# A kernel of a graph layer, a mixing layer and routed experts: sums over 25 keys in its first sort, read across rows in place of trees of additions

## The edit

`found`, which is keys by columns, is read by a view with the keys as the innermost axis, and one `tensor_reduce` along that axis gives the sum of 13 or 12 rows. The reduce of the first 13 keys writes `pos`; that of the other 12 writes `lo`, which is free there, and one addition adds it to `pos`. Neighbours in the sum lie one row of `found` apart: 56 elements in the first piece, 336 in the second, 4 bytes each. What comes before (L1109) and behind is as it was.

```diff
                     for q, key in enumerate(keys):
                         v.go(stt(found[:, q, :], upto_here[:, key, :], shift[:, key:key + 1], is_key[:, key, :], ALU.add, ALU.mult))
                     v.join()
-                    left = len(keys)
-                    while left > 1:
-                        keep = (left + 1) // 2
-                        v(tt(found[:, 0:left - keep, :], found[:, 0:left - keep, :], found[:, keep:left, :], ALU.add))
-                        left = keep
+                    by_place = found[:, 0:len(keys), :].rearrange("p k c -> p c k")
                     if keys[0] == 0:
-                        v(cp(pos[:, here], found[:, 0, :]))
+                        v(red(pos[:, here], by_place, AX.X, ALU.add))
                     else:
-                        v(tt(pos[:, here], pos[:, here], found[:, 0, :], ALU.add))
+                        v(red(lo[:, here], by_place, AX.X, ALU.add))
+                        v(tt(pos[:, here], pos[:, here], lo[:, here], ALU.add))
```

## What the kernel has to compute

```python
xn = layernorm(x)                                   # x: 3125 x 256
# graph layer: 50000 edges (src, dst, weight)
support = xn @ hamilton(weight)
agg = segment_sum(edge_weight[:, None] * support[dst], src, 3125)
gnn = tanh(batchnorm(agg) * gamma + beta)
# mixing layer: linear attention over 8 heads, then an MLP of 1024 hidden
x = x + gnn + mix(xn)
# expert layer: 32768 edges of a graph attention give each node its gates,
# top 2 of 4 experts, each 256 -> 512 -> 256 with gelu
x = x + experts(layernorm(x), gates)
```

## The kernel as it stood

| | before |
|---|---|
| median of three runs | 1659.23 us |
| the profiled execution: its own time, its span | 1658.19 us, 1656.4 us |
| PE busy | 1256.0 us (76%) |
| DVE busy | 1150.9 us (69%), 3598 instructions |
| POOL busy | 1120.6 us (68%) |
| ACT busy | 493.5 us (30%) |
| chain that ended last, by engine | PE 57%; DVE 21%; DMA 8%; issue 5%; ACT 5%; POOL 3% |

### One profiled run, no edit

How to read it: one execution, slowest core, us unless ns; L and a number is a source line. 1 busy time by engine, 2 the same in 40 slices (tenths; PEclk the granted TensorE clock), 3 DMA queues, 4 the chain that set the end, 5 groups by cost and what they waited for, 6 DMA issues and landing times.

```text
span 1656.4 us, 19276 instructions
## 1 busy us (share of the span) xinstructions
PE 1256.0 (76%) x4676; PEld 787.4 (48%) x4676; DVE 1150.9 (69%) x3598; ACT 493.5 (30%) x975; POOL 1120.6 (68%) x1166
## 2 busy tenths in 40 slices
PE   0006975599999878777777877797299999999944
PEld 0004732255556544444444444475276666666733
DVE  7985456888899689999789999875821123223667
ACT  0003511222221434444444444332341222232232
POOL 2777777777777677777777777770177777777540
PEclk9999965699999869999979999957569999999967
DMA  6000120000000233333333333366012122222148
GB/s 161 9 2 21 57 65 2 2 2 3 2 2 3 58 102 105 103 105 106 104 104 104 105 104 104 106 92 128 15 12 73 36 48 62 76 50 48 28 85 261
DMA packets 98458, 109.85 MB, mean 66 GB/s; under 512 B 41634, under 2 KB 81724, under 8 KB 98364
## 3 DMA queue, kind: packets, MB, share of 16 engines
q0 software_dynamic: 43520, 62.08, 16.8%
q1 hardware_dynamic: 41708, 42.01, 7.8%
q10 hardware_dynamic: 13136, 4.69, 1.1%
HBM read 85.66 MB, written 23.03 MB: 66 GB/s over the span
## 4 chain that ended last, share of the span: by engine, by line
PE 57%; DVE 21%; DMA 8%; issue 5%; ACT 5%; POOL 3%; DVEq 1%; ACTq 0%; POOLq 0%
PE bank L915 11%; PE bank L969 10%; PE bank L980 10%; DMA RT<-table,POSI 7%; PE bank L887 5%; PE bank L877 5%; PE bank L896 4%; ACT RT L669 3%; POOL RT L549 2%; PE bank L855 2%; PE bank L819 2%; PE bank L817 1%; DVE RR L1339 1%; DVE RR L1075 1%; DVE RR L1338 1%
## 5 line engine op out<-in xcount | busy, mean ns | idle before, releaser
L549 POOL DMA_INDIRECT RT<-table,POSI x440 | 422.6, 960 | 142.0 <-PE bank L915 78.6
L537 POOL DMA_INDIRECT recs<-RS,POSI x392 | 389.4, 993 | 156.0 <-issue 123.7
L915 PE MATMUL bank<-RT 128*128 128x256 f32 x880 | 328.1, 466 | 105.0 <-ACT RT L669 52.9
L669 ACT ACTIVATE RT<-RR,RS 128x128 f32<-128x128 f16 x440 | 229.5, 525 | 328.3 <-PE bank L915 324.5
L563 POOL DMA_INDIRECT RR<-table,SRCSI x256 | 247.4, 966 | 81.3 <-issue 81.3
L915 PEld LDWEIGHTS bank<-RT 128*128 128x128 f32 x880 | 162.4, 217 | 232.7 <-ACT RT L669 147.7
L1338 DVE TENSOR_SCALAR RR<-iota,K,VAL 128x256 f16<-128x256 f16 x516 | 184.5, 358 | 10.3 <-PE bank L877 8.1
L1339 DVE TENSOR_SCALAR RR<-iota,K,KI 128x256 f16<-128x256 f16 x516 | 190.1, 369 | 0.0
L969 PE MATMUL bank<-XN,RQ 128*128 128x512 f32 (+1 forms) x448 | 183.1, 564 | 5.2 <-ACT RT L709 4.7
L980 PE MATMUL bank<-RQ,RT 128*128 128x256 f32 x800 | 177.7, 381 | 0.0
L980 PEld LDWEIGHTS bank<-RQ,RT 128*128 128x128 f32 x800 | 152.6, 191 | 29.7 <-issue 9.3
(11 more groups left out here) (384 smaller groups left out, 1680.7 us busy)
## 6 DMA issues: line engine op xcount, KB each, us to landing
RT<-table,POSI POOLq DMA_INDIRECT x440, 2.8
recs<-RS,POSI POOLq DMA_INDIRECT x392, 2.1
y_dram<-ring_n SPq DMA_DIRECT2D x20, 256.0 KB, 2.2
y_dram<-ring_t SPq DMA_DIRECT2D x20, 256.0 KB, 2.2
RQ<-in_L_ffn_W SPq DMA_DIRECT2D x2, 2048.0 KB, 11.7
RR<-table,SRCSI POOLq DMA_INDIRECT x256, 2.4
RQ<-y_dram SPq DMA_DIRECT2D x8, 512.0 KB, 8.9
RR<-y_dram SPq DMA_DIRECT2D x8, 512.0 KB, 10.0
```

The source lines that it names most:

```text
L537: gp.indirect_dma_start(recs, at_index(POSI, c), REC[:, c, :], None).then_inc(scattered[h], 16)
L549: gp.indirect_dma_start(ROWS[j % 16], None, table1, at_index(POSI, j)).then_inc(slot[j % 16], 16)
L669: act.activation(SW[j % 8], of_chunk[j // BUNCH % 2][:, :, j % BUNCH], ACT.Copy, scale=REC[:, j:j + 1, 2]).then_inc(sw_ready, 1)
L915: mm(B[j // 2 % 4][:, 0:D], SW[j % 8], ROWS[j % 16], start=(j % 2 == 0), stop=(j % 2 == 1)).then_inc(seg_done, 1)
```

## Forecast, written ahead of the run

VectorE was taken to set the pace at the first sort: about 13.1 us go, 16.7 us and 0.1 us of gaps come, so sort and end move 3.7 us later. Forecast 1663 us, range 1657 to 1669 us.

## Measured

New time over old: 1.0022, so close to no change.

| | before | after |
|---|---|---|
| median | 1658.17 us (16 runs, 1654.20 to 1659.95) | 1660.95 us (16 runs, 1657.96 to 1664.67) |
| the profiled execution: its own time, its span | 1658.19 us, 1656.4 us | 1658.36 us, 1656.6 us |
| DVE busy | 1150.9 us, 3598 instructions | 1155.6 us, 3584 instructions |
| PE busy | 1256.0 us | 1252.3 us |

The ratio of after to before is 1.0022, with a 95% interval of 1.0013 to 1.0032: 0.22% slower, 3.6 us. The two medians by themselves lie 2.8 us apart. The profiled execution of the kernel before stands at its median; that of the kernel after is 2.6 us under its own.

The account below looks back on a forecast made before the run.

Parts of the forecast that it names:

- The price of an element: First sort's four new reductions on VectorE: strided reads at 1.63 ns an element, about 180 ns a start, 16.7 us in all.
- What goes: First sort on VectorE: 16 additions and two copies, 11.9 + 0.5 us, and 0.7 us of gaps, about 13.1 us.
- The passage to the end: From sort to projections VectorE never rests, so every microsecond there counts in full; the end moves 3.7 us, 0.2%.
- The prediction's sum: First sort on VectorE: 13.1 us go, 16.7 us and 0.1 us of gaps come, so 3.7 us longer.
- the stride costs nothing: New reductions: 1.04 ns an element, 150 ns a start, 10.8 us; kernel 1657 us, 2.2 us gained; no separate chance.
- a slope of 2.1 ns an element: New reductions: L1777's steeper slope, some 21 us, kernel 1667.5 us; slower by over 0.3% had chance 0.23.

## Looking back

### Why the prediction was right, and where it was short

The cause of the measured loss, 0.22% or 3.6 us, is that the reductions which replace the trees read their 9,800 elements with a stride. They took 17.2 us, where 16 additions and two copies had taken 12.4 us, on VectorE, whose work at that place sets the end. With `found` laid out so that the same sums are read from neighbours the four reductions took 10.8 us: 1.04 ns an element in place of 1.65 ns.

- **The price of an element** was the step that decided, and it held. The prediction took 1.63 ns and a start of 180 ns from two older reductions that also read with a stride, of 768 and of 208 elements, and had 16.7 us for all four; 17.2 us were measured, 1.65 ns and 265 ns. Had it gone by one of 800 neighbours in 980 ns, close in size to the first of them, the change would have gained 2.2 us. The Trainium skill, page "SBUF — State Buffer", section "Door 1: The DMA port swizzle", gives a reason: SBUF is read in lines of 16 bytes, and an access that crosses to a new line pays a penalty. The runs agree that a strided read of 4-byte elements is dear, at 1.65 against 1.04 ns; whether lines of 16 bytes are why, no run here separates.
- **What goes**, 13.1 us by the prediction, was counted right. From start to next start the large piece's first tree with its copy took 5.35 us and its second tree, without the last addition that both kernels have, 4.62 us; in the small piece the same took 1.69 and 1.41 us, 13.1 us in all. The reductions in their place took 7.5 and 6.9 us, and 1.50 and 1.40 us. The prediction said about 4 us lost in the large piece and 0.4 us won in the small one; 4.2 and 0.2 us were measured. With the reductions in the small piece alone the kernel took the time of before (ratio 1.0002).
- **The passage to the end.** The prediction counted every microsecond of VectorE there at its full size, since nothing lets VectorE rest before the projections. It argued this from the chain of waits alone, and the pair of profiles seemed to deny it: the layer norm starts 5.2 us later, but the spans are 1656.4 and 1656.6 us. Other runs decided. With each reduction done twice, 21.7 us of lag at the layer norm, the kernel lost 21.9 us (18.9 to 24.7); with eight useless additions behind the trees of the kernel before, 4.4 us of lag, it lost 4.3 us (2.0 to 6.6). In the profiled execution of before TensorE was granted 0.50 of its clock from 146 to 150 us, 1.2 GHz, while it multiplied without a pause; in that of after it was granted 1.00, 2.4 GHz, and so the profiled pair hid the loss. A kernel with the reductions in the small piece alone, VectorE as early as before and the full clock there, took 100.2 us from the layer norm's start to the last transfer of the projections' results, as the kernel after did, where before took 104.6 us; so 4.4 us of the lag are the clock's. The Trainium skill, page "TensorE: Matmul & The Clock Gate", section "What's actually happening", says that the clock has two states and that the engine's recent activity sets them; the trace agrees on the two levels, 0.50 and 1.00. TensorE's work there is the same in these kernels and began at 135.37 us in before and at 135.53 us with the small piece's reductions alone, and yet only the former was granted 0.50. Why that was so stays open.
- **One microsecond was not foreseen.** The loop of block ends behind the sort holds the same 24 instructions, but VectorE sat idle before them for 5.6 us in place of 4.5 us. This is why the lag at the layer norm is 5.2 us and not 4.0 us. The prediction's sum has no term for it. The sum came to 3.7 us and the ratio to 3.6 us, and that they agree so closely is luck: VectorE's lag was 5.2 us, and the loss at the end, with an interval of 2.2 to 5.3 us, is too coarse to tell 3.7 from 5.2 us.
- **The rivals.** One was that the stride costs nothing and the kernel gains 2.2 us, the other a slope of 2.1 ns an element, read from two shapes only 16 elements apart, and 1667.5 us. The profile refutes both with 1.65 ns an element: 7467 ns for 4,368 and 1465 ns for 728.

### What to carry to other kernels

A tree of additions replaced by one reduction saves instructions, but not elements: a tree over n rows makes n - 1 row sums, a reduction reads n rows. Unless the rows are so short that starting an instruction is most of its price, the time of one element decides, and a reduction across rows reads with a stride. Take its price from reductions in the trace that also read with a stride, and before turning the layout round look at who writes it, for here the writer paid 3.7 us of the 6.4 us that the reader won. And for effects of a few microseconds read one pair of profiles only after comparing the granted clock of the same stretch in both.

### What the runs showed of the hardware

- The price of a stride on VectorE, 4-byte elements: reading for a reduction 1.65 ns in place of 1.04 ns an element, alike at 224 and at 1,344 bytes between neighbours (the small piece and the large lie on one line with it). Writing at 52 bytes: 25 multiply-adds of 336 columns 15.9 us in place of 12.2 us; those of 56 columns stayed at 4.9 us. Why the short ones are spared no run shows.
- VectorE's idle time in a short loop: the loop of block ends, with the same instructions in each kernel, had 4.5 us of idle time before and 4.6 us with the delay of eight additions ahead of it, 4.9 us with the small piece's reductions or with each reduction twice, and 5.6 us both after the change and with the keys as neighbours. In these last two VectorE paused twice in a turn of six instructions, by about 0.54 and 0.27 us, in the others once, by 0.44 to 0.59 us. The last two have as many VectorE instructions ahead of the loop as each other and the fewest of all; that the loop's place in the program is the cause is only argued.
- Between kernels whose VectorE was equally early at the layer norm (103.22 and 103.36 us), TensorE's clock at the start of the projections, 0.50 against 1.00 from 146 to 150 us, made 4.4 us up to the last transfer of the projections' results (207.79 and 203.54 us).
